# Products with values in two calls a group instead of four, in the first attention of an eight-stage kernel

### Which function is being tuned?

```python
x = x + _L0_attn_a_ref(_layernorm(x), Wq, Wk, Wv, Wo)      # the layer in question
x = x + _L0_ffn_ref(...)                                   # then seven more layers

def _L0_attn_a_ref(x, Wq, Wk, Wv, Wo):
    Q, K, V = (proj(Wq), proj(Wk), proj(Wv))               # (B, 16, T, 8)
    ...
    scores = scale * jnp.einsum('bhtd,bhsd->bhts', Q, kb)
    scores = jnp.where(future[None, None], -jnp.inf, scores)
    m_new = jnp.maximum(m, jnp.max(scores, axis=-1, keepdims=True))
    p = jnp.exp(scores - m_new)
    l = corr * l + jnp.sum(p, axis=-1, keepdims=True)
    acc = corr * acc + jnp.einsum('bhts,bhsd->bhtd', p, vb)
    ...
    return jnp.einsum('btm,nm->btn', O, Wo)                # O = acc / l
```

### What does the change do?

`values` now does two key blocks in one call: first blocks 0 and 3, then blocks 1 and 2. The calls for group n - 1 stood after each of the four heads (hh = 0, 1, 2, 3) of group n; now they stand after hh = 0 and hh = 2. The number and shapes of the matmuls stay as they are.

```diff
--- before.py
+++ after.py
@@ -414,19 +414,21 @@
         scores(b, h + 1, 2, bank(M, 4, 256, 256)).then_inc(scored.sem, scored.tick(n, "tail", half))
         M.freed[4] = (S["a_exped"], (n, "tail", half))
 
-    def values(n, si):
-
-        b, g, i, valued, N = n // 4, n % 4, n // 4 % 2, S["a_valued"], 512 - 128 * si
-        if si == 0:
+    def values(n, pair):
+
+        b, g, i, valued = n // 4, n % 4, n // 4 % 2, S["a_valued"]
+        if pair == 0:
             take(pe, M, 5)
             if g == 0:
                 pe.wait_ge(S["a_va"].sem, S["a_va"].at(b))
             pe.wait_ge(S["a_seen"].sem, S["a_seen"].at(n, "tail", 1))
-        for j in range(4):
-            m = pe.matmul(bank(M, 5, N, 128 * si, 32 * j, 32 * j + 32), M.a_VA[:, i, si, 4 * g + j, :],
-                          M.a_PT[:, (4 * n + j) % 8, A_AT[si]:A_AT[si] + N],
-                          start=(si == 0), stop=(si == 3), skip_group_check=True)
-        if si == 3:
+        for si in ((0, 3), (1, 2))[pair]:
+            N = 512 - 128 * si
+            for j in range(4):
+                m = pe.matmul(bank(M, 5, N, 128 * si, 32 * j, 32 * j + 32), M.a_VA[:, i, si, 4 * g + j, :],
+                              M.a_PT[:, (4 * n + j) % 8, A_AT[si]:A_AT[si] + N],
+                              start=(si == 0), stop=(si == 2), skip_group_check=True)
+        if pair == 1:
             m.then_inc(valued.sem, valued.tick(n))
             M.freed[5] = (S["a_ol"], (n,))
 
@@ -474,13 +476,11 @@
     for jj in range(5, 9):
         maxima(2, jj)
     values(0, 0)
-    values(0, 1)
     own_exps(1, 2)
     maxima(2, 9)
     maxima(2, 10)
-    values(0, 2)
+    values(0, 1)
     maxima(3, 0)
-    values(0, 3)
     maxima(3, 1)
     turn_tensor(pe, S, M, 0, 3, 0, M.XN, (S["normed"], (0, 3)))
     maxima(3, 2)
@@ -505,7 +505,8 @@
                 tail(n, hh // 2)
             if hh == 1 and n + 1 < 16:
                 rows(n + 1)
-            values(n - 1, hh)
+            if hh % 2 == 0:
+                values(n - 1, hh // 2)
             if hh == 2:
                 attn_turned(pe, S, M, n - 2, 4)
             for jj in ahead[3 * hh + 2:3 * hh + 3]:
@@ -526,8 +527,8 @@
     attn_turned(pe, S, M, 14, 4)
     for u in range(2):
         spread_scale(pe, S, M, 1, u)
-    for si in range(4):
-        values(15, si)
+    for pair in range(2):
+        values(15, pair)
 
 
 def attn_a_vector(dve, S, M):
```

### Where does the old version spend its time?

One profiled execution on the slowest core, in us unless ns is written; L12 is line 12 of the kernel. 1 busy time (PEld: TensorE's weight loads), 2 busy tenths in 40 slices (PEclk: granted clock), 3 DMA queues, 4 the chain that ended last, 5 costly groups with the idle time before them and its releaser, 6 DMA issues.

```text
span 984.4 us, 16354 instructions
## 1 busy us (share of the span) xinstructions
PE 868.9 (88%) x5984; PEld 492.4 (50%) x5984; DVE 778.3 (79%) x1808; ACT 421.1 (43%) x702; POOL 365.7 (37%) x459
## 2 busy tenths in 40 slices
PE   7889999989999989889999996899999878988676
PEld 3434544444434356564444442475677457766345
DVE  5678888877787867888778669768967997788987
ACT  2445555664434434453543349233322335433233
POOL 6282233332344354441454451223021344444331
PEclk9899999999999999987999999899999899988898
DMA  5373212302000000000000000000000000000000
GB/s 125 90 204 100 66 50 50 102 12 113 1 0 1 0 1 2 1 1 1 1 0 1 1 0 1 4 1 1 1 1 1 1 1 1 2 3 2 1 11 33
DMA packets 11532, 24.33 MB, mean 25 GB/s; under 512 B 1323, under 2 KB 7635, under 8 KB 11315
## 3 DMA queue, kind: packets, MB, share of 16 engines
q1 hardware_dynamic: 11152, 22.30, 7.8%
q10 hardware_dynamic: 294, 0.91, 0.4%
HBM read 15.69 MB, written 7.34 MB: 23 GB/s over the span
## 4 chain that ended last, share of the span: by engine, by line
PE 55%; DVE 36%; issue 4%; ACT 2%; POOL 2%; DMA 0%; DVEq 0%; ACTq 0%; POOLq 0%
PE ps L1082 5%; PE ps L1076 5%; PE ps L1089 5%; PE ps L426 3%; PE ps L376 3%; DVE XN L173 3%; DVE a_MN L556 2%; PE ps L396 2%; PE ps L2191 1%; PE ps L2026 1%; PE ps L1117 1%; PE ps L1061 1%; PE ps L1058 1%; DVE q_A L1700 1%; DVE st L92 1%
## 5 line engine op out<-in xcount | busy, mean ns | idle before, releaser
L1321 POOL TENSOR_TENSOR f_Y<-f_Y,f_TT 128x512 f32<-128x512 f32 x54 | 69.9, 1295 | 120.7 <-DVE f_TT L1175 120.2
L556 DVE TENSOR_REDUCE a_MN<-ps 128x1 f32<-128x384 f32 (+3 forms) x154 | 93.2, 637 | 23.5 <-PE ps L379 21.9
L680 ACT ACTIVATE a_PT<-ps 128x1024 f32<-128x1024 f32 x56 | 57.4, 1025 | 55.2 <-PE ps L396 54.9
L126 POOL TENSOR_TENSOR rs<-t,mhalf 128x4 f32<-128x4 f32 (+1 forms) x32 | 35.9, 1121 | 109.3 <-DVE t L104 108.5
L1269 ACT ACTIVATE f_HH<-ps,pack_zero 128x512 f32<-128x512 f32 x64 | 44.0, 687 | 67.9 <-PE ps L1076 67.9
L1175 DVE SCALAR_TENSOR_TENSOR f_TT<-ps,pack_zero,f_X 128x512 f32<-128x512 f32 x64 | 47.7, 746 | 30.1 <-PE ps L1089 29.1
L1082 PE MATMUL ps<-f_XS,pack_zero 128*128 128x512 f32 x128 | 70.6, 634 | 0.0
L1076 PE MATMUL ps<-f_XS,pack_zero 128*128 128x512 f32 x128 | 68.6, 618 | 1.4 <-DVE f_XS L1044 0.9
L1089 PE MATMUL ps<-f_HH,pack_zero 128*128 128x512 f32 x128 | 66.5, 601 | 1.9 <-DVE f_TT L1175 1.9
L376 PE MATMUL ps<-a_KS,a_QS 72*128 72x128 bf16 (+3 forms) x224 | 53.8, 303 | 9.0 <-DVE a_MN L556 8.1
L776 POOL TENSOR_SCALAR_AFFINE_SELECT a_PT<-a_PT 128x256 f32<-128x256 f32 x64 | 26.2, 414 | 84.7 <-ACT a_PT L680 84.2
(11 more groups left out here) (346 smaller groups left out, 2120.9 us busy)
## 6 DMA issues: line engine op xcount, KB each, us to landing
scratch<-a_parts SPq DMA_DIRECT2D x16, 384.0 KB, 3.4
a_QS<-scratch SPq DMA_DIRECT2D x14, 288.0 KB
a_KS<-scratch SPq DMA_DIRECT2D x42, 96.0 KB
pack_one<-in_one SPq DMA_DIRECT2D x1, 2694.5 KB, 9.6
pack_zero<-in_zero SPq DMA_DIRECT2D x3, 884.5 KB, 4.6
X<-in_x SPq DMA_DIRECT2D x4, 256.0 KB, 10.2
out_x<-X SPq DMA_DIRECT2D x4, 256.0 KB, 2.0
a_QS<-a_MT SPq DMA_DIRECT2D x42, 4.0 KB
```

Source lines behind the costliest of these rows:

```text
L556: dve.tensor_reduce(M.a_MN[:, n % 2, ti, h0:h0 + k], bank(M, M.bank["a_max", n, jj], 128 * (ti + 1) * k).rearrange("p (a c) -> p a c", a=k ...
L680: act.activation(M.a_PT[:, c % 8, 0:1024], M.ps[:, a * 512:a * 512 + 1024], ACT.Exp).then_inc(made.sem, made.tick(n, hh))
L1321: pool.tensor_tensor(M.f_Y[:, i, :], M.f_Y[:, i, :], M.f_TT[:, u % 3, :], ALU.add).then_inc(made.sem, made.tick(n, u))
```

### How long did it take before?

| | before |
|---|---|
| time, median of 3 runs | 996.2 us (994.43 to 999.7) |
| profiled execution, its own time | 986.17 us |
| its span | 984.4 us |
| mean granted TensorE clock, share of full speed | 0.956 |
| TensorE matmul busy over the span | 868.9 us (88%) |
| VectorE busy over the span | 778.3 us (79%) |
| TensorE / VectorE busy in 175 to 200 us (inside the attention) | 23.29 us / 21.07 us of 25 |
| granted clock in 175 to 200 us | 1.00 |
| line 426, products with values | 512 matmuls, 47.7 us busy |

### What did the forecast say?

TensorE and VectorE were taken to set the pace in turn through two raw-score banks. Terms 0.7 - 0.49 - 0.1 gave about +0.1 us a group, +1 to +2 us over 12 to 14 groups on 996.2: 997 us, range 992 to 1001.5.

### Faster or slower?

New time over old: 1.0054, so slower.

Over 20 executions of each kernel the median went from 994.57 us (989.44 to 1001.12) to 999.75 us (996.26 to 1008.96). The ratio is 1.0054, 95% interval 1.0035 to 1.0073: slower by half a per cent, 3.5 to 7.3 us.

The account below looks back on a forecast made before the run.

Parts of the forecast that it names:

- the wait before the division grows by 0.7 us: Before VectorE's normalization: blocks 1 and 2 now stand ahead of the transposes, so its 0.47 us wait grows to about 1.2.
- the 0.49 us before reduce 5 go: VectorE's 0.49 us wait before reduce 5, for maxima that stood behind block 1, should vanish from each group.
- most of the 0.15 us before reduce 2 go: VectorE's 0.15 us wait before reduce 2 mostly goes: without block 3 at hh = 3 TensorE reaches the next group earlier.
- two calls less save 0.5 to 0.8 us of TensorE's time a group: Two of four entries into the 32-column products go, 0.23 us each, perhaps as much on leaving; counts only where VectorE waits.
- The way to a faster kernel that the forecast left open: Pairs save 0.6 us a group on the chain over 14 groups: about 989 us; chance of over 0.5% faster 0.15.
- 0.7 - 0.49 - 0.1: Net per group: longer wait before normalization, less the waits before reduces 5 and 2; about +0.1 us.

### Why the time came out as it did

**The cause.** The change made the kernel slower by 5.2 us (3.5 to 7.3), and the shown part of the loss, 3.45 us, is made by the paired calls in the loop over groups 2 to 13. With the pairs there alone the kernel took 998.48 us against 993.66, ratio 1.0055 (1.0031 to 1.0079), as much as the whole change within the intervals. With the pairs only in groups 14, 15 and at the close the ratio was 1.0004 (0.998 to 1.0028). VectorE divides one finished group by its row sums in each turn of the loop, so the time between two such divisions is the time of a group. In the traces a plain group, one without extra work, went from 10.20 to 10.55 us. The distance from the first to the twelfth division went from 118.10 to 121.55 us, and was 121.58 us with the pairs in the loop alone; the kernel before gave 118.10 and 118.11 us in two profiles. The granted clock there is 1.00 before and after. These 3.45 us (0.35%) are the lower end of the ratio's interval.

The remaining 1.7 us of the median are not placed. With only the products of group 0, ahead of the loop, and the closing products in pairs the kernel took 996.32 against 993.55 us, ratio 1.0023 (1.0004 to 1.0042), which could hold them. But in single profiles the start says nothing of this: it moved by 4 us between two profiles of one and the same kernel. The stretch behind the twelfth division took 39.85 us at a clock of 0.87 after, against 35.69 at 1.00 and 36.40 at 0.95 in two profiles of the kernel before. It took 39.85 at 0.87 also in the kernel with pairs only at the end, whose median was no slower.

**Mechanism.** VectorE takes row maxima (reduces 0 to 10 of a group) from raw scores that TensorE writes into two banks, and both engines work in a fixed order. A call with one block kept TensorE from the scores for 0.36 to 1.00 us; a pair does for 1.22 us, and the transposes that the division needs add 0.60 behind one of them. Two costs add up. With blocks 1 and 2 paired alone, VectorE's wait before the division grew from 0.47 to 1.11 us and the group by 0.26 us; with blocks 0 and 3 paired alone the group grew by 0.10 us. Together that is 0.36, where the whole change has 0.35. Moving the transposes ahead of the pair of blocks 1 and 2 removed the wait before the division; 0.65 us appeared before the next reduce, and the group took 10.30 us. That is the length with blocks 0 and 3 paired alone. So the first pair costs its 0.26 us by standing ahead of the transposes, and what that order leaves is the cost of the second.

**Forecast: the wait before the division grows by 0.7 us.** Right: it grew by 0.64 us, in each of eleven groups running.

**Forecast: the 0.49 us before reduce 5 go.** Right for that reduce. Not seen: 0.16 us came back before reduce 7. The raw scores of job 6 go into the bank of the row maxima's transposes, which VectorE frees only with its copy. Job 6 now began 0.47 us after job 5, where before it was 0.23, and its weight load had waited 0.35 us for that copy; block 1 had filled the place. Job 7 then came too late for a VectorE that had gained time. This is read from one group's trace, but fits the runs: the wait of 0.15 to 0.16 us is there in each kernel whose block 1 had moved, and not in the one that paired only blocks 0 and 3.

**Forecast: most of the 0.15 us before reduce 2 go, because TensorE reaches the next group earlier without block 3. This step failed.** The wait grew to 0.26 us. TensorE did arrive earlier, but block 0 needs the mask of the tail (key block 2 of the last two heads), which is scores, exponentials (0.61 us) and mask (0.65 us) behind one another on three engines. Block 3 had filled that time. Without it TensorE stood waiting 0.17 us: the call began 3.59 us after the division where block 0 had begun at 3.71, and lasted 0.22 us longer (1.22 against 1.00). That is the 0.10 us a group that the pair of blocks 0 and 3 cost by itself, where a gain of 0.1 was forecast. With block 3 left in its place and only blocks 1 and 2 paired, the wait was 0.16 us.

**Forecast: two calls less save 0.5 to 0.8 us of TensorE's time a group, by the idle time of the weight load on entering and leaving the products.** Mis-sized. Apart, the four blocks took 1.00, 0.70, 0.57 and 0.36 us, 2.63 in all; the pairs take 1.22 and 1.22 us (from their start to that of the next work), 2.44. The saving is 0.19 us. The idle time of the weight load at issue, taken for the price of an entry, occurs inside the pairs too, 55 times in 122 us against 32 in 130. The way to a faster kernel that the forecast left open, 989 us through this saving, did not come about.

**Sum.** Forecast was 0.7 - 0.49 - 0.1, about +0.1 us a group, and +1 to +2 us in all. Measured in a plain group: 0.64 us more before the division, 0.11 before reduce 2, 0.16 before reduce 7, 0.49 less before reduce 5 and 0.08 less of idle time too short to be listed: together 0.34 of the 0.35 us that the group lost. The loop lost 3.45 us. The direction was right, but the loss of 5.2 us is a multiple of the 1 to 2 forecast. That 997 us lies only 2.8 us from the measured 999.75, inside the range, is in part luck: it started from 996.2 us, the median of three runs, where 20 executions gave 994.57. The forecast put 0.69 on a change within 0.5% and 0.16 on slower by more; the ratio 1.0054 lies at that border, its interval on both sides.

The Trainium skill, page "Perfetto Trace Analysis", section "Matmul Optimizations", says that TensorE scales its power with use, and that it is therefore important for matmuls to run back-to-back in batches. In this loop the granted clock was 1.00 before and after, so longer batches had no clock to win, and they cost 0.35 us a group. The same page, section "Optimization Strategy", says that a gap which repeats through a stretch can mean too little buffer space for the next tile. Here such a gap, 1.11 us in eleven groups running, came from the order of TensorE's work alone; whether a third bank would have hidden it was not tried.

### What carries over to other kernels?

Where one engine serves another through two buffers, the work that stands between two refills counts, not the number of calls. Here 1.22 us of products and 0.60 us of transposes stood where 0.57 and 0.60 had been, and a reduce lasts 0.56 to 0.69 us. Of the orders measured, the spread one was the fastest; pieces still shorter were not tried. Before a call is moved, ask what it filled: here block 3 covered a chain over three engines, and block 1 the wait for a copy. If a long piece can't be cut, let what the consumer needs next go ahead of it: the transposes ahead of the pair gave back 0.25 of the 0.35 us. And compare stretches that repeat to 0.01 us, not whole spans that differ by 9 us between two profiles of one kernel.

### What was not expected of the hardware?

- Float32 products of four heads, each in 32 columns of the array, took 1.00, 0.70, 0.57 and 0.36 us for 512, 384, 256 and 128 columns when single, and 1.22 us for 512 + 128 as for 384 + 256: 640 columns either way. Joining calls saved 0.05 to 0.14 us each, much less than the 0.23 us of idle weight load at each of the 32 waits before suggested.
- The granted clock at the start of the stage and in its last groups differed between two profiles of the same code, the kernel before: 1.00 and 0.83 between 60 and 70 us, 1.00 and 0.95 behind the twelfth division. In the profile of after, TensorE stood idle for 3.90 us until a transfer of row maxima had landed at 70.96 us, the clock was 0.50 from 70 to 80 us (the lower level, 1.2 GHz), and the same products took 2.36 us where they take 1.28 at full clock.
